# K's parts by parity, stores on GpSimd's queue, and the local layers' buffers in the long convolution's operand

## The chip, the cores and the metric

The kernel runs on the 8 cores of one Trainium2 chip; cores 0 to 3 lie on one die, 4 to 7 on the other. Each core computes one stretch of the tokens of one of the two sequences, and no core waits for another. Each has its own TensorE (PE), VectorE (DVE), ScalarE (ACT), GpSimd (POOL) and SyncE (SP), and 16 DMA engines. SP and ACT issue transfers from queues of their own; in the kernel before, GpSimd issues none. The metric is the device time of the slowest core in microseconds (us): 1713.95 us, median of 3 runs from 1713.34 to 1722.56.

## The reference, cut to what matters

Two blocks work on x (2 sequences, 2048 tokens, 256 channels); `mod` holds shifts, scales and gates computed from a condition.

```python
h = layernorm(x) * (1 + ca) + sa
Q, K, V = h @ Wq.T + bq, h @ Wk.T + bk, h @ Wv.T + bv        # 16 heads of 16
scores = (g * (Q Wcross) K^T + (1 - g) * Q (M K)^T) / 4       # causal, softmax
x = x + ga * (softmax(scores) V @ Wo.T + bo)
x = x + gb * ffn0(layernorm(x) * (1 + cb) + sb)               # 256 to 1024 (gated), twice 1024 to 1024, to 256
# second block
u = shortconv(h @ w_in + b_in); x0, x1, v = split(u)
v = v * x1
out = (longconv(v, k) + v * filt_bias) * x0 @ w_out + b_out   # k: 1024 taps for each channel
x = x + ga * out
y = layernorm(x) * (1 + cb) + sb
for l in range(2):                                            # local layers, window 128, 8 heads of 64
    y = y + local_attention(shift(y) @ wqkv[l]) @ wo[l]
    y = y + gated_ffn(layernorm(shift(y)) @ w1[l]) @ w2[l]
x = x + gb * y
```

## The kernel before, in words

The program is a row of stages, each a block (`nc.Block`) at whose end all engines meet: setup, projection of the first attention (`attn0_project`), its scores (`attn0_scores`), its output (`attn0_out`), the feed-forward net (`ffn0`), the long convolution (`conv_inputs`, `long_conv`, `conv_out`) and two local layers (`attn1`, a layer norm, `ffn1`). The order on each engine is the order in which the code is written. In the scores PE's own order comes from a planner, `order()`, with costs in ns; it counts 3900 ns (`TURNED`) from a head's row maxima, read by DVE, to the first score that uses them.

**Projection.** The 2048 tokens go in 4 tiles of 512. For each, PE computes K, V and Q (line 535 to 537), ACT and DVE leave each of K and Q in two parts, a high one (HI) and a rest (LO), in `parts` (line 701, 741, 711, 759), and SP stores these to DRAM, in `qk_parts`: 4 issues of 512 KB a tile (line 660). Behind each tile's stores SP waits until they have landed, and then loads head 0's rows of this tile (`Stacks.load`, line 602 to 607) ahead of the next tile's stores.

**Stacks.** For each head the scores use two tiles: QS, 128 partitions by 2048, and KS, 128 by 1024. Half 0 (partitions 0 to 63) holds the even blocks of 128 keys in KS, half 1 the odd ones. In each half QS has Q HI twice (32 rows), then Q LO (16 rows); KS has K HI, K LO and K HI. So one half of one head takes five loads: Q HI read twice into 32 rows (256 KB, line 602), three of K (64 KB each, line 605), in which every other block of 128 of a DRAM row is taken, so in pieces of 512 bytes, and Q LO (128 KB, line 607). Then there are rows of constants (line 615 to 617), and 2 rows of the head's maxima.

**Scores.** QS and KS of 4 heads lie in a ring. A first pass (PE line 1084, DVE line 1029) finds each query's maximum; DVE, GpSimd (`split`, line 1000 to 1003), PE and DVE (`mrow`, line 1024) turn the maxima into rows, and SP sends these into QS (`maxima`, line 963). A second pass (PE line 1107, ACT's exp line 1059) computes the exponentials, and PE sums the values (line 1123). SP's queue in this stage: head 0's last tile, the loads and constants of heads 1, 2 and 3, the maxima of head 0, and then for each head h the maxima of head h+1, the loads of head h+4 (once head h is done with its stacks) and four stores of head h's output (line 984). ACT's queue has head 0's last tile of half 1.

**Long convolution and local layers.** `R` (256 channels by `NJ` columns in every partition) is the operand that `long_conv` multiplies with strips of the filter; nothing reads it afterwards. `conv_out` loads its weights (line 1750 to 1752) and then the convolution's result (line 1755), and PE multiplies. The local layers allocate their buffers behind it: SP issues the loads of the first layer's weights and tables (line 2373 to 2377) in the layer norm `ln3`, whose end waits for the tables, DVE then builds `masks` (line 2394 to 2398), and `attn1` starts. The weights of each `ffn1` and of the second layer's attention are loaded in the layer norm ahead of that `ffn1`.

Of the kernel before, what the change touches and what calls it, by code (L numbers as in the profile page):

```python
# [32 lines left out]
P = 128  # L33
D = 256
# [86 lines left out]
class Core:  # L121


    def __init__(self, nc, stack, io):
# [18 lines left out]
        self.qk_parts = dram("qk_parts", [2, 2, D, S])  # L143
# [422 lines left out]
def attn0_project_weights(core, st):  # L566
    io = core.io
    square = [P, DC, D]
    return Weights(core, st, "a0p_", [
# [50 lines left out]
def attn0_project(core, H, VV, W, pad_row, one_rows, stacks):  # L620
# [5 lines left out]
    parts_out = [core.sem(f"a0p_parts_out{b}") for b in range(2)]  # L626
# [12 lines left out]
    with ExitStack() as st:  # L639
# [10 lines left out]
        with nc.Block() as block:  # L650

            @block.sync
            def _(sp):
                sp.dma_start(pad[:], io["pad_keys"]).then_inc(pad_in, 16)
                for u in range(ALL.n):
                    for w, x in ((1, KI), (0, QI)):
                        sp.wait_ge(bank_read, AT[u, x] + 1)
                        for part in range(N_PARTS):
                            dst = core.qk_parts[w, part].rearrange("(c p) s -> p c s", p=P)[:, :, ALL.at(u)]
                            sp.dma_start(dst, parts[u % 2][:, w, part].bitcast(F32)).then_inc(parts_out[u % 2], 16)  # L660
# [1946 lines left out]
```

## Time and profile before

| | |
|---|---|
| profiled execution: time / span of the slowest core (2) | 1719.25 / 1717.5 us |
| spans of cores 0 to 7 | 1713.1, 1715.6, 1717.5, 1715.8, 1716.0, 1710.4, 1707.7, 1692.5 us |
| busy share of the span: PE, PEld, DVE, ACT, POOL | 85, 61, 55, 39, 2% |
| DMA of core 2 | 101.16 MB, mean 59 GB/s |
| granted clock of PE, mean of core 2 | 0.921 |

The profile gives for every engine what it executed, and for its idle time what ended it. PE is matmul, PEld the weight load that overlaps it; "SPq" rows are issues of transfers, and an issue takes the time that the queue's sequencer spent on it, not the transfer's. The columns DMA share and GB/s count the 16 DMA engines together: 0.06 is one engine busy all the time. The granted clock is 1.0 at 2.4 GHz and 0.5 at 1.2 GHz. All times are of core 2.

### The profile page before, as it was taken

How to read it: one execution, taken by the hardware profiler on the slowest of the kernel's cores; microseconds unless marked ns; L12 is line 12 of the kernel's file. 1: busy time of each engine (PE TensorE's matmuls, PEld its weight loads, DVE VectorE, ACT ScalarE, POOL GpSimd, SP SyncE). 2: the span in 40 equal slices, each digit the busy share in tenths (PEclk: the TensorE clock that was granted, in tenths of full speed). 3: DMA queues.
4: the chain of work that ended last, by engine and by line, in shares of the span. 5: the costliest groups of instructions: out<-in, count | busy, mean ns of one | idle time of the engine just before them, and what ended most of it. 6: DMA issues, size and time to landing. Idle time of an engine off the chain costs nothing. (4 is left out here: it accounts for less than half of the span.)

```text
span 1717.5 us, 31627 instructions; the slowest of 8 cores (1692.5 to 1717.5 us)
## 1 busy us (share of the span) xinstructions
PE 1464.0 (85%) x13140; PEld 1040.6 (61%) x13140; DVE 952.5 (55%) x1920; ACT 661.9 (39%) x1267; POOL 30.0 (2%) x98
## 2 busy tenths in 40 slices
PE   6644999999999965899998999987886689788977
PEld 2532444444444352799997999945784345475547
DVE  5534788887788415954439534285311355455546
ACT  3410666666666613211102111157332245534552
POOL 2100000000000000000000000000000000000000
PEclk9865899999999968999999999999998699989998
DMA  6252012121210021222112112020494200110010
GB/s 176 91 178 74 22 45 56 41 60 41 56 46 26 8 66 43 65 71 62 50 37 62 62 62 62 2 76 1 126 227 100 91 1 1 57 47 1 1 52 16
DMA packets 86723, 101.16 MB, mean 59 GB/s; under 512 B 13552, under 2 KB 70288, under 8 KB 84915
## 3 DMA queue, kind: packets, MB, share of 16 engines
q1 hardware_dynamic: 81756, 97.39, 19.9%
q10 hardware_dynamic: 4856, 2.27, 0.5%
q8 instruction: 72, 1.18, 0.3%
q14 instruction: 39, 0.32, 0.1%
HBM read 85.75 MB, written 13.20 MB: 58 GB/s over the span
## 5 line engine op out<-in xcount | busy, mean ns | idle before, releaser
L1029 DVE TENSOR_REDUCE a0s_mx<-PS 128x1 f32<-128x512 f32 (+3 forms) x688 | 350.2, 563 | 98.2 <-PE PS L1084 91.6
L1059 ACT ACTIVATE a0s_PT<-PS 128x1024 f32<-128x1024 f32 (+1 forms) x208 | 201.4, 993 | 141.2 <-PE PS L1107 137.2
L1084 PE MATMUL PS<-a0s_KS,a0s_QS 49*128 49x512 f32 (+3 forms) x688 | 219.5, 435 | 24.0 <-PEq L650 22.1
L1123 PE MATMUL PS<-a0s_PT,a0s_VU 128*17 128x384 f32 (+3 forms) x1856 | 192.8, 431 | 0.5 <-ACT a0s_PT L1059 0.5
L1107 PE MATMUL PS<-a0s_QS,a0s_KS 51*128 51x512 f32 (+3 forms) x640 | 164.5, 422 | 25.9 <-DMA a0s_QS<-a0s_mrow 23.9
L1084 PEld LDWEIGHTS PS<-a0s_KS,a0s_QS 49*128 49x128 f32 x688 | 116.9, 202 | 94.2 <-DVE a0s_mx L1029 55.1
L1364 PE MATMUL PS<-f_B,f_w_hi 128*128 128x424 f32 x384 | 138.4, 361 | 22.3 <-DVE f_B L529 13.9
L1405 ACT ACTIVATE f_tmp<-PS,f_sh 128x424 f32<-128x424 f32 x64 | 39.4, 616 | 258.5 <-PE PS L1366 253.4
L1365 PE MATMUL PS<-f_B,f_w_hi 128*128 128x424 f32 x384 | 137.2, 357 | 0.0
L1366 PE MATMUL PS<-f_B,f_w_lo 128*128 128x424 f32 x384 | 137.1, 357 | 0.0
L1365 PE MATMUL PS<-f_A,f_w_hi 128*128 128x424 f32 x320 | 113.4, 354 | 0.0
L1364 PE MATMUL PS<-f_A,f_w_hi 128*128 128x424 f32 x320 | 113.4, 354 | 0.0
L1366 PE MATMUL PS<-f_A,f_w_lo 128*128 128x424 f32 x320 | 113.3, 354 | 0.0
L1107 PEld LDWEIGHTS PS<-a0s_QS,a0s_KS 51*128 51x128 f32 x640 | 89.6, 196 | 35.3 <-DMA a0s_QS<-a0s_mrow 24.9
L1706 PE MATMUL PS<-strip,lc_R 128*16 128x48 f32 x4608 | 82.5, 239 | 11.6 <-DMA strip<-kpad 7.8
L1364 PEld LDWEIGHTS PS<-f_B,f_w_hi 128*128 128x128 f32 x384 | 72.9, 190 | 29.7 <-issue 25.6
L1706 PEld LDWEIGHTS PS<-strip,lc_R 128*16 128x16 f32 x4608 | 78.1, 106 | 16.0 <-issue 15.1
L1082 PEld LDWEIGHTS PS<-above,lower 64*128 64x128 bf16 x448 | 25.4, 96 | 86.5 <-DVE a0s_mx L1029 77.1
L1366 PEld LDWEIGHTS PS<-f_B,f_w_lo 128*128 128x128 f32 x384 | 72.8, 190 | 2.0
L1365 PEld LDWEIGHTS PS<-f_B,f_w_hi 128*128 128x128 f32 x384 | 72.9, 190 | 1.7
L1082 PE MATMUL PS<-above,lower 64*128 64x128 bf16 x448 | 66.5, 231 | 8.2 <-DVE a0s_mx L1029 8.2
L527 DVE CAST f_A<-f_tmp 128x424 fp32r<-128x424 f32 x64 | 24.4, 381 | 86.6 <-ACT f_tmp L1405 85.5
(259 smaller groups left out, 2408.4 us busy)
## 6 DMA issues: line engine op xcount, KB each, us to landing
strip<-kpad SPq DMA_DIRECT2D x32, 600.0 KB, 6.9
f_raw<-in_h SPq DMA_DIRECT2D x32, 512.0 KB, 3.5
qk_parts<-a0p_parts SPq DMA_DIRECT2D x16, 512.0 KB, 4.3
a0s_QS<-qk_parts SPq DMA_DIRECT2D x30, 256.0 KB
a0s_KS<-qk_parts SPq DMA_DIRECT2D x90, 64.0 KB
f_raw<-in_w SPq DMA_DIRECT2D x16, 256.0 KB, 2.6
a0s_QS<-qk_parts SPq DMA_DIRECT2D x30, 128.0 KB
a_wqkv<-in_wqkv SPq DMA_DIRECT2D x2, 1536.0 KB
```

The costliest lines, as they stand in the source:

```text
L527: nc.vector.tensor_copy(hi, x).then_inc(sem, 1)
L1029: nc.vector.tensor_reduce(mx[h % 2][:, q, 2 * j + half:2 * j + half + 1], ps[:, 0:width(q, j, half)], AX_X, ALU.max).then_inc(p1_read, 1)
L1059: nc.scalar.activation(pt[:, :, lo:(qc + 1) * T0], PS[:, at:at + 2, lo - qc * T0:T0], ACT.Exp).then_inc(exp_done, 1)
L1082: nc.tensor.matmul(ps[:, w - P:w], core.lower2[tile(half, HALF), part], core.above2[tile(half, HALF), part], start=(part == 0), stop=True, ...
L1084: nc.tensor.matmul(ps[:, 0:w], QS[h % RING][tile(half, STK), q * P:(q + 1) * P], KS[h % RING][tile(half, STK), j * T0:j * T0 + w], start=n ...
L1107: nc.tensor.matmul(ps, KS[h % RING][tile(half, AUG), m * P:(m + 1) * P], QS[h % RING][tile(half, AUG), lo:(qc + 1) * T0], start=not diag, ...
L1123: mm = nc.tensor.matmul(PS[32 * g:32 * g + HD0 + 1, OB, i0 * P:T0], VU[h % RING][:, kt], probs[:, g, i0:], start=(kt == 0), stop=(kt >= ends),
L1364: nc.tensor.matmul(out, w_hi, x_hi[:, k, cols(t)], start=(k == 0), stop=False)
L1365: nc.tensor.matmul(out, w_hi, x_lo[:, k, cols(t)], start=False, stop=False)
L1366: mm = nc.tensor.matmul(out, w_lo, x_hi[:, k, cols(t)], start=False, stop=(k == n_k - 1))
L1405: nc.scalar.activation(tmp[p % TMP][:], PS[:, DENSE_BANK + i % 4, 0:T], ACT.Gelu, scale=sh[:, c.o:c.o + 1]).then_inc(gelu_s, 1)
L1706: mm = nc.tensor.matmul(PS[32 * q:32 * q + NI, b, i * OW:(i + 1) * OW], Rs[b][:, c, j0:j0 + NI], strips.buf[b][:, c, r:r + OW, lag], start ...
```

## The change

**K by parity.** `qk_parts` becomes `q_parts` and `k_parts`; the latter holds the even blocks of 128 keys in one half and the odd ones in the other. ACT and DVE leave K's parts in this order already in `parts` (DVE's LO part in 4 instructions of 256 columns where there were 2 of 512). K's stores become 4 of 256 KB a tile with pieces of 1 KB, Q's stay 2 of 512 KB. A stack's load is now four transfers: Q HI twice, K HI twice (32 whole rows, 128 KB), K LO (64 KB), Q LO.

**Order of SP's queue.** In the projection head 0's loads of a tile stand behind the next tile's stores. `LAID` = 2 tiles are loaded there; tiles 2 and 3, all of head 1, and the constants of heads 1 and 2 are issued at the opening of the scores by SP (half 0) and ACT (half 1) side by side. SP then loads head 2, sends head 0's maxima, and loads head 3 behind them.

**Stores.** The outputs' stores go to GpSimd's queue: head h's behind `split(h + 1)`.

**Arena.** `R` and the local layers' buffers are views of one buffer, `arena`. The local layers' first loads, memsets and masks move into `conv_out`, its own weights are loaded in `long_conv`, and the weights of `ffn1` and of the next layer's attention are issued in `attn1`. The layer norms have no loads any more. Both `ffn1` share their weights' buffers.

The diff, cut:

```diff
+LAID = 2
...
-        by_parity = lambda ap: ap.rearrange("r (e two c) -> two r e c", two=2, c=P)[half]
...
+        twice = lambda ap: ap.broadcast_to([2, *ap.shape[1:]])
+        queue.dma_start(qs[at:at + 2 * HD0, first:end].bitcast(F32), twice(q[HI:HI + 1, rows, first:end])).then_inc(done, 16)
+        queue.dma_start(ks[at + HD0:at + 3 * HD0, blocks].bitcast(F32), twice(k[HI:HI + 1, half, rows, blocks])).then_inc(done, 16)
+        queue.dma_start(ks[at:at + HD0, blocks].bitcast(F32), k[LO, half, rows, blocks]).then_inc(done, 16)
         queue.dma_start(qs[at + 2 * HD0:at + 3 * HD0, first:end].bitcast(F32), q[LO, rows, first:end]).then_inc(done, 16)
...
+                    elif u <= LAID:
+
+                        sp.wait_ge(k_out[(u - 1) % 2], 64 * ((u - 1) // 2 + 1))
+                        sp.wait_ge(q_out[(u - 1) % 2], 32 * ((u - 1) // 2 + 1))
                         for half in range(2):
-                            stacks.load(sp, 0, half, stacks.first_in[u], u * T0, (u + 1) * T0)
+                            stacks.load(sp, 0, half, stacks.first_in[u - 1], (u - 1) * T0, u * T0)
...
+                            op = nc.scalar.activation(k_by_block(parts[b][:, 1, HI, c]), by_block(bank((u, x), c)), ACT.Identity, bias=bk[:, c:c + 1])
...
+            def opening(queue, half):
+
+                for u in range(LAID, ALL.n):
+                    stacks.load(queue, 0, half, stacks.first_in[u], u * T0, (u + 1) * T0)
+                stacks.load(queue, 1, half, stack_in[1])
+                for p in (1, 2):
+                    stacks.constants(queue, p, half, pad_row, one_rows)
...
-                    for half in range(2):
-                        stacks.load(sp, h, half, stack_in[h % RING])
-                        stacks.constants(sp, h, half, pad_row, one_rows)
+                opening(sp, 0)
+                stacks.load(sp, 2, 0, stack_in[2])
+                stacks.load(sp, 2, 1, stack_in[2])
                 maxima(0)
+                for half in range(2):
+                    stacks.constants(sp, 3, half, pad_row, one_rows)
+                    stacks.load(sp, 3, half, stack_in[3])
...
+                def store(h):
+
+                    pool.wait_ge(o_sb, h + 1)
+                    for g in range(4):
...
+                        pool.dma_start(dst[:, i0:], src[:, i0:]).then_inc(o_out[h % 2], 16)
+
                 for h in range(RING):
                     unpack(h)
                 for h in range(NH0):
                     split(h)
+                    if h >= 1:
+                        store(h - 1)
...
+                opening(act, 1)
...
-def long_conv(core, R, strips):
+def long_conv(core, R, strips, ahead):
...
+                ahead.start(sp)
...
                     sp.dma_start(yc[u][:], src).then_inc(y_in[u], 16)
+                local.load(sp)
+
+            @block.gpsimd
+            def _(pool):
+                local.clear(pool)
...
+                local.mask(dve)
...
+            def next_weights(sp):
+                self.ffn_w[layer].start(sp)
+                if layer + 1 < DEPTH:
+                    self.attn_w[layer + 1].start(sp)
...
+        arena = Arena(core, stack, D * NJ)
+        R = arena.all[:].rearrange("p (d j) -> p d j", d=D)
+        local = Local(core, arena)
```

Three places of the order show what moved. Behind a name stand partitions by elements of the destination; "waits" names semaphores.

SP at the end of the projection, before: from head 0's loads of tile 2 to the stage's end.

```order
L602 DMA a0s_QS<-qk_parts 32x1x512 [waits a0p_parts_out0]
L605 DMA a0s_KS<-qk_parts 16x2x128 x3
L607 DMA a0s_QS<-qk_parts 16x512
L602 DMA a0s_QS<-qk_parts 32x1x512
L605 DMA a0s_KS<-qk_parts 16x2x128 x3
L607 DMA a0s_QS<-qk_parts 16x512
L660 DMA qk_parts<-a0p_parts 128x2x512 [waits a0p_bank_read]
L660 DMA qk_parts<-a0p_parts 128x2x512
L660 DMA qk_parts<-a0p_parts 128x2x512 [waits a0p_bank_read]
L660 DMA qk_parts<-a0p_parts 128x2x512
L650 UNCONDITIONAL_BRANCH [waits a0p_parts_out1]
L956 UNCONDITIONAL_BRANCH [waits barrier_Pool_Activation_PE_DVE_SP_release]
```

The same place now: from head 0's loads of tile 1.

```order
L629 DMA a0s_KS<-k_parts 16x256
L630 DMA a0s_QS<-q_parts 16x512
L627 DMA a0s_QS<-q_parts 32x1x512
L628 DMA a0s_KS<-k_parts 32x1x256
L629 DMA a0s_KS<-k_parts 16x256
L630 DMA a0s_QS<-q_parts 16x512
L689 DMA k_parts<-a0p_parts 128x2x256 [waits a0p_bank_read]
L689 DMA k_parts<-a0p_parts 128x2x256 x3
L693 DMA q_parts<-a0p_parts 128x2x512 [waits a0p_bank_read]
L693 DMA q_parts<-a0p_parts 128x2x512
L678 UNCONDITIONAL_BRANCH [waits a0p_k_out1,a0p_q_out1,a0p_q_out0,a0p_k_out0]
L1004 UNCONDITIONAL_BRANCH [waits barrier_Pool_Activation_PE_DVE_SP_release]
```

The stores of the last tile (line 660, now 689 and 693) stood behind a wait for tile 2's stores and their ten loads; now the eight loads of tile 1 stand there, whose wait is for a tile stored long before. Tile 2's loads are gone from the stage.

SP around head 0's maxima (line 963, now 1011) in the scores, before:

```order
L602 DMA a0s_QS<-qk_parts 32x1x2048
L605 DMA a0s_KS<-qk_parts 16x8x128 x3
L607 DMA a0s_QS<-qk_parts 16x2048
L615 DMA a0s_KS<-pad_row 1x8x128
L616 DMA a0s_KS<-one_rows 2x1024
L617 DMA a0s_QS<-one_rows 1x2x1024
L963 DMA a0s_QS<-a0s_mrow 2x16x128 [waits a0s_m_sb]
L963 DMA a0s_QS<-a0s_mrow 2x16x128
L963 DMA a0s_QS<-a0s_mrow 2x16x128 [waits a0s_m_sb]
L963 DMA a0s_QS<-a0s_mrow 2x16x128
L602 DMA a0s_QS<-qk_parts 32x1x2048 [waits a0s_pv_done]
L605 DMA a0s_KS<-qk_parts 16x8x128 x3
```

and now, from the second half of head 2's load:

```order
L627 DMA a0s_QS<-q_parts 32x1x2048
L628 DMA a0s_KS<-k_parts 32x1x1024
L629 DMA a0s_KS<-k_parts 16x1024
L630 DMA a0s_QS<-q_parts 16x2048
L1011 DMA a0s_QS<-a0s_mrow 2x16x128 [waits a0s_m_sb]
L1011 DMA a0s_QS<-a0s_mrow 2x16x128
L638 DMA a0s_KS<-pad_row 1x8x128
L639 DMA a0s_KS<-one_rows 2x1024
L640 DMA a0s_QS<-one_rows 1x2x1024
L627 DMA a0s_QS<-q_parts 32x1x2048
L628 DMA a0s_KS<-k_parts 32x1x1024
L629 DMA a0s_KS<-k_parts 16x1024
```

The maxima stood behind heads 1, 2 and 3, of which SP issued all; they now stand behind tiles 2 and 3 of head 0, half of head 1, and head 2. Head 3's load is behind them.

GpSimd in the scores, before, from head 1's `split`:

```order
L1000 CAST a0s_coarse<-a0s_neg 128x16 [waits a0s_neg]
L1002 CAST a0s_mparts<-a0s_coarse 128x16 [waits a0s_coarse]
L1003 TENSOR_TENSOR a0s_mparts<-a0s_neg,a0s_coarse 128x16
L1000 CAST a0s_coarse<-a0s_neg 128x16 [waits a0s_p1_ps0,a0s_neg]
L1002 CAST a0s_mparts<-a0s_coarse 128x16 [waits a0s_coarse]
L1003 TENSOR_TENSOR a0s_mparts<-a0s_neg,a0s_coarse 128x16
L992 COPY a0s_VU<-VV 128x272 [waits a0s_pv_done]
L1000 CAST a0s_coarse<-a0s_neg 128x16 [waits a0s_p1_ps0,a0s_neg]
```

and now:

```order
L1041 CAST a0s_coarse<-a0s_neg 128x16 [waits a0s_neg]
L1043 CAST a0s_mparts<-a0s_coarse 128x16 [waits a0s_coarse]
L1044 TENSOR_TENSOR a0s_mparts<-a0s_neg,a0s_coarse 128x16
L1053 DMA o_dram<-a0s_O 17x3x128 [waits a0s_o_sb]
L1053 DMA o_dram<-a0s_O 17x3x128
L1053 DMA o_dram<-a0s_O 68x1x128 x2
L1041 CAST a0s_coarse<-a0s_neg 128x16 [waits a0s_p1_ps0,a0s_neg]
L1043 CAST a0s_mparts<-a0s_coarse 128x16 [waits a0s_coarse]
L1044 TENSOR_TENSOR a0s_mparts<-a0s_neg,a0s_coarse 128x16
L1053 DMA o_dram<-a0s_O 17x3x128 [waits a0s_o_sb]
L1053 DMA o_dram<-a0s_O 17x3x128
L1053 DMA o_dram<-a0s_O 68x1x128 x2
```

Four stores (line 1053) and their wait for ACT's copy stand between one head's `split` and the next one's.

## Rows read from the trace of the kernel before

**Rows 1.** Waits of core 2, whole span: engine, line, releaser, total us, times, longest

```profile
PE PS L1107 <- DMA a0s_QS<-a0s_mrow: 23.9, 4, 22.8
...
PE PS L1084 <- PEq L650: 22.1, 1, 22.1
...
DVE Y L2370 <- DMA tab<-in_tables: 8.2, 1, 8.2
```

**Rows 2.** Timeline, PE around the projection's end: start, us, instruction, idle before

```profile
95.55 0.39 PE L537 MATMUL PS<-a0p_H_hi,a0p_w_lo 128*128 128x512 f32 x1
...
118.01 0.44 PE L1084 MATMUL PS<-a0s_KS,a0s_QS 49*128 49x128 f32 x1 [22.07 <-PEq L650]
```

**Rows 3.** Timeline, SP queue, projection: issues, with what stands between them

```profile
79.38 0.64 SPq L602 DMA_DIRECT2D a0s_QS<-qk_parts  x1
...
84.72 3.16 SPq L660 DMA_DIRECT2D qk_parts<-a0p_parts  x4
...
93.05 0.59 SPq L602 DMA_DIRECT2D a0s_QS<-qk_parts  x1
...
110.29 3.15 SPq L660 DMA_DIRECT2D qk_parts<-a0p_parts  x4
```

**Rows 4.** Timeline, SP queue, opening of the scores: two of its issues

```profile
154.84 0.61 SPq L602 DMA_DIRECT2D a0s_QS<-qk_parts  x1
...
155.50 4.71 SPq L605 DMA_DIRECT2D a0s_KS<-qk_parts  x3
...
162.95 35.27 SPq L963 DMA_DIRECT2D a0s_QS<-a0s_mrow  x4
```

**Rows 5.** Row maxima: form and first start (line 1024), and PE when they landed

```profile
L1024 DVE CAST a0s_mrow<-PS x5: 269/278/279, 146.2 to 279.1; 32x128 fp32r<-32x128 f32 x5
...
173.10 0.58 PE L1107 MATMUL PS<-a0s_QS,a0s_KS 51*128 51x256 f32 x2 [22.82 <-DMA a0s_QS<-a0s_mrow]
```

**Rows 6.** Windows: from:to, us, busy of PE PEld DVE ACT POOL, PEclk, DMA share, GB/s

```profile
110.00:118.00 8.00, 0.00 (x0) 0.02 (x1) 0.09 (x2) 0.00 (x0) 0.15 (x1) 0.50 0.76 276
...
166.00:168.00 2.00, 0.00 (x0) 0.00 (x0) 0.00 (x0) 0.00 (x0) 0.00 (x0) 0.50 0.12 49
...
205.00:213.00 8.00, 7.51 (x64) 4.01 (x67) 6.70 (x14) 6.58 (x10) 0.00 (x0) 1.00 0.38 93
...
213.00:222.00 9.00, 9.00 (x94) 3.71 (x86) 7.56 (x15) 6.49 (x10) 0.93 (x4) 1.00 0.13 50
...
222.00:229.00 7.00, 6.97 (x85) 3.74 (x81) 5.91 (x12) 3.17 (x8) 0.00 (x0) 1.00 0.08 24
...
229.00:232.00 3.00, 2.74 (x24) 1.37 (x24) 2.13 (x6) 1.51 (x2) 0.00 (x0) 1.00 0.00 0
```

**Rows 7.** Timeline, SP queue, head 1's second pass

```profile
204.97 0.62 SPq L602 DMA_DIRECT2D a0s_QS<-qk_parts  x1
...
211.39 12.41 SPq L984 DMA_DIRECT2D o_dram<-a0s_O  x4
...
224.10 2.00 SPq L963 DMA_DIRECT2D a0s_QS<-a0s_mrow  x2
```

**Rows 8.** Timeline, SP queue, last head's stores and the next stage

```profile
610.39 2.87 SPq L984 DMA_DIRECT2D o_dram<-a0s_O  x4
...
618.65 0.59 SPq L1158 DMA_DIRECT2D a0o_sums<-o_dram  x1
```

**Rows 9.** Timeline, output projection, layer norm and first attention of the local layers

```profile
1311.45 0.94 SPq L1755 DMA_DIRECT2D co_yc<-y_dram  x2
...
1315.19 1.15 DVE L1764 SCALAR_TENSOR_TENSOR co_z<-VB,co_fb,co_yc 128x384 f32<-128x384 f32 x2 [1.15 <-DMA co_yc<-y_dram]
...
1328.69 0.35 SPq L2373 DMA_DIRECT2D pads<-in_local_pads  x1
...
1339.15 0.87 DVE L454 TENSOR_SCALAR Y<-ln_xc,mod 128x384 f32<-128x384 f32 x2
...
1348.27 0.23 DVE L2370 TENSOR_SCALAR Y<-Y,ll_edge_keep 128x2 f32<-128x2 f32 x1 [8.25 <-DMA tab<-in_tables]
...
1351.35 2.90 PE L1991 MATMUL PS<-Y,a_wqkv 128*128 128x384 f32 x4 [14.55 <-PEq L479]
```

**Rows 10.** Timeline, ACT, start of the first local feed-forward

```profile
1503.32 0.62 ACT L2282 CAST f_w_hi<-f_w 128x512 fp32r<-128x512 f32 x1 [0.73 <-DMA f_b<-in_l_b]
```

More of the change, by code:

```diff
@@ L15 @@
 import itertools
+import math
 from contextlib import ExitStack
@@ L625, in attn0_project @@
         core.sem("a0p_" + n) for n in names.split())
-    parts_out = [core.sem(f"a0p_parts_out{b}") for b in range(2)]
+    k_out, q_out = ([core.sem(f"a0p_{n}_out{b}") for b in range(2)] for n in "kq")
+    of_parity = lambda half: slice(half * T0 // 2, (half + 1) * T0 // 2)
+    blocks = lambda ap: ap.rearrange("p (e c) -> p e c", c=P)
+    k_by_block = lambda ap: ap.rearrange("p (two e c) -> p e two c", two=2, c=P)
+    by_block = lambda ap: ap.rearrange("p (e two c) -> p e two c", two=2, c=P)
     h_hi, h_lo, w_hi, w_lo = (core.sem("a0p_" + n) for n in "h_hi h_lo w_hi w_lo".split())
@@ L655, in _ @@
                 for u in range(ALL.n):
[L656 to L660, printed above, removed]
+                    own = slice(u * T0 // 2, (u + 1) * T0 // 2)
+                    sp.wait_ge(bank_read, AT[u, KI] + 1)
+                    for part in range(N_PARTS):
+                        for half in range(2):
+                            dst = core.k_parts[part, half].rearrange("(c p) s -> p c s", p=P)[:, :, own]
+                            sp.dma_start(dst, parts[u % 2][:, 1, part, :, of_parity(half)].bitcast(F32)).then_inc(k_out[u % 2], 16)
+                    sp.wait_ge(bank_read, AT[u, QI] + 1)
+                    for part in range(N_PARTS):
+                        dst = core.q_parts[part].rearrange("(c p) s -> p c s", p=P)[:, :, ALL.at(u)]
+                        sp.dma_start(dst, parts[u % 2][:, 0, part].bitcast(F32)).then_inc(q_out[u % 2], 16)
                     if u == 0:
@@ L1730, in _, with conv_out @@
                 act.wait_ge(y_out, 16 * QUADS * PARTS)
-def conv_out(core, VB, X0):
+def conv_out(core, VB, X0, W, local):
     nc, io, PS, X = core.nc, core.io, core.PS, core.X
     T = CONV.w
-    w_in, gbo_s, z_s, o_ps, o_sb, x_done = (core.sem("co_" + n) for n in "w_in gbo z o_ps o_sb x_done".split())
+    gbo_s, z_s, o_ps, o_sb, x_done = (core.sem("co_" + n) for n in "gbo z o_ps o_sb x_done".split())
     y_in = [core.sem(f"co_y_in{b}") for b in range(2)]
@@ L1774, in _ @@
             def _(pe):
-                pe.wait_ge(w_in, 48)
+                pe.wait_ge(W.loaded, W.all)
                 for u in range(CONV.n):
@@ L1872, in attn1_weights, with attn1 @@
         ("headsum", [P, 2], [(WHOLE, io["headsum"])])])
-def attn1(core, layer, Y, Yn, W, tab, masks, zero_edge):
+def attn1(core, layer, Y, Yn, W, tab, masks, zero_edge, sync_work):
     nc, io, PS = core.nc, core.io, core.PS
@@ L2198, in _, with ffn1_weights, shared @@
                 dve.wait_ge(edge_s, 1)
[L2201 removed]
+def ffn1_weights(core, place):
     io = core.io
[L2203 removed]
+    buffers = {}
+    def shared(name, shape):
+        if name[3:] not in buffers:
+            buffers[name[3:]] = place(name[3:], shape)
+        return buffers[name[3:]]
+    return [Weights(core, shared, f"f1{layer}_", [
         ("w1", [P, DC, 2 * HID], [(WHOLE, by_chunk(io["l_w1"][layer]))]), ("w2", [P, HC, D], [(WHOLE, io["l_w2"][layer])]),
[L2205 removed]
+        ("b1", [P, 2, HC], [(WHOLE, io["l_b1"][layer])]), ("b2", [P, DC], [(WHOLE, io["l_b2"][layer])])]) for layer in range(DEPTH)]
 def ffn1(core, layer, Y, H, W, zero_edge):
@@ L2413, in local_layers @@
                               lambda c, u: H[:, c, u * tiles.w:(u + 1) * tiles.w],
-                              lambda c: lgb[:, layer, 0, c:c + 1], lambda c: lgb[:, layer, 1, c:c + 1], W,
-                              attn_w[layer + 1].start if layer + 1 < DEPTH else None)
-                    ffn1(core, layer, dst, H, W, zero_edge)
+                              lambda c: lgb[:, layer, 0, c:c + 1], lambda c: lgb[:, layer, 1, c:c + 1], None)
+                    ffn1(core, layer, dst, H, W, self.zero_edge)
 def program(nc, io):
@@ L2461, in program @@
                     conv_inputs(core, H, VB, X0, R, W, strips)
-                long_conv(core, R, strips)
-                conv_out(core, VB, X0)
-        local_layers(core)
+                long_conv(core, R, strips, out_w)
+                conv_out(core, VB, X0, out_w, local)
+        local.run()
 def columns(v):
```

193 lines of the change are left out of this document (106 added, 87 removed).

## The prediction

> **What bounds the kernel now.** I read the waits of the slowest core first, then the timelines of PE and of SP's queue around the two longest, then the windows with the DMA columns, and last the local layers. Two waits of PE stand alone and follow each other [rows 1]: 22.1 us from the projection's last product (95.55) to the scores' first (118.01) [rows 2], and 22.8 us until head 0's maxima have landed in QS, at 173.1 [rows 5]. Everything behind PE shifts with them, since the stages meet at barriers.
>
> The first is SP's doing: it stores a tile, waits for the landing, issues head 0's loads of this tile, and only then stores the next. Tile 1's stores are issued at 84.72, its loads at 93.05, tile 3's stores at 110.29 [rows 3]: (110.29 - 84.72) / 2 = 12.8 us a tile, and PE had its last product at 95.55 [rows 2].
>
> The second has two parts. The maxima were ready at 146.2 [rows 5]; SP came to them at 162.95, behind three heads' loads, one of whose K triples took 4.71 us to issue [rows 4]; and they landed 10 us later. What they landed behind is in the windows: at 166 to 168 the DMA share is 0.12 at 49 GB/s, which is two of sixteen engines, nothing else moving [rows 6]. Head 4's load shows the same alone: issued from 205.0 to 211.4 [rows 7], share 0.38 until 213 and then 0.13 at 50 GB/s until 222 [rows 6]. Two engines carry one kind of load: by its size (512 KB a head, 10.5 us at 50 GB/s) the Q HI load, which reads 16 rows twice into 32. So the opening is bounded by two engines more than by the queue's issues, and they need 222 - 205 = 17.0 us for a head, 15.8 with the start (1.2) taken off, in a row of loads. Check: tile 3 (5 us) and three heads (47.4) from 118.0 give 171.6 with the start, and the trace has 173.1.
>
> **The projection's end.** SP is free of the constants at 79.38. Then six stores at 3.16 / 4 = 0.79 us are 4.7 us, and eight loads at (84.72 - 79.38) / 10 = 0.53 us [rows 3] are 4.3; three sets of stores and two of loads end at 79.4 + 14.1 + 8.6 = 102.1. Before, the last issue ended at 113.44 and PE began 4.6 us later, which gives 106.7. By the transfers: a tile's 2 MB took the 7.7 us from 110.29 to 118.0, of which some 2 are start and landing, so 5.6 in a row [rows 3, 6]; the two busy engines carry three of these and two tiles' loads (5 us each with K on them, below): 80.6 + 16.8 + 10 = 107.4, and 1.9 to the barrier. I take 109.3, a gain of 8.7. The K parts' two extra DVE instructions a tile lie under PE's products and cost nothing; uncovered they are some 0.2 us each.
>
> **The opening.** K HI is now loaded like Q HI, 16 rows read twice into 32, so I put it on the same two engines: 256 KB a head at 50 GB/s is 5.2 us more; the four small loads that go held about 1 us of their time. A head costs 15.8 + 4.2 = 20.0 us in a row. Tiles 2 and 3 of head 0 (192 KB each on the two engines, 3.9 us, and the rest) are 5 us each. SP's and ACT's queues issue faster, but share these engines, and head 0's maxima go out behind head 2: 109.3 + 1.2 + 10 + 20 + 20 + 1.2 for the maxima = 161.7, against 173.1. Both waits together give 11.4 us, and not the 45 that they show.
> Bounds: if K HI is spread over all engines, a head is 15.3 and a tile 4: 150.3, a gain of 22.8. If the maxima waited for no load, PE's own order would bind: it had its other work done at 173.10 - 22.82 = 150.3 [rows 5], now 8.7 earlier, 141.6, a gain of 31.5. On the other side 24 us a head and 6 a tile give 171.7, a gain of 1.4. I take the value nearest to the row of the like load.
> The Trainium skill, "DMA: Bandwidth & Descriptors", section on why a DMA increments its semaphore by 16, says that a transfer runs on as many engines, up to 16, as divide the slowest dimension of both sides, the lowest-numbered ones. By that rule a row pair read twice has 2, the same 2 for Q and K, and the maxima's 2 rows too; the share of 0.12 to 0.13 agrees. It speaks against this change: it halves K's requests but concentrates them.
>
> **The steady heads.** Before, head 4's load ran from 205.0 to 222, the outputs' stores (share 0.08, 24 GB/s, one engine) to 229, and the maxima issued at 224.1 [rows 6, 7] landed among them; PE waited at most 23.9 - 22.8 = 1.1 us for maxima in all later heads [rows 1]. Now the load takes 17.0 + 4.2 = 21.2 us, to 226.2, the stores are on another queue, and the maxima land at about 227.5. The limit is the 229 of before, so a load may take 22.8 us, and I cost this at 0, with 0 to 12 us in the range: each us above 22.8 counts for 12 loads. GpSimd's stores stand between two `split`s. SP's four issues took 2.87 us [rows 8]; the trace shows no issue by GpSimd. Head 0 is done with its stacks by 205.0 and the next maxima go out at 224.1 [rows 7]; its output is copied soon after the one, and the next `split` lies just before the other, so 15 us or more stand free, and even 3.5 us an issue hides. At the end nothing hides them: the last stores took 618.65 - 610.39 = 8.3 us to the next stage [rows 8]. Spread over more engines they gain up to 4, issued slowly they lose up to 5; I take 0.
> The same page puts the first byte of a transfer issued by GpSimd at about 1 us and that of SP's at 0.6; by that the end would be 0.4 us later, which changes nothing; no row here shows it.
>
> **The local layers.** `conv_out` had the convolution's result at 1315.19, issued at 1311.45 behind three weight loads of 1.4 us [rows 9]: 1.4 gained. The layer norm's last DVE work ends at 1339.15 + 0.87 = 1340.0; then come 8.25 us for the tables, the masks, and PE starts at 1351.35 [rows 9]. The loads are now issued at about 1311 instead of 1328.69, so what landed at 1348.2 lands at about 1330.5, 9 us ahead of need, and the masks stand in DVE's wait for PE and ACT in `conv_out`. What is left behind 1340.0 is the edge (0.23) and some 0.7 to the barrier: PE starts at 1340.95, 10.4 gained. The late thing next is the norm itself. The convolution's result is ahead of these loads in the queue, so they don't delay it. In the first `ffn1` ACT's 0.73 for weights [rows 10] and about 0.5 of SP's issues in the norm go: 1.2. The second has no such wait. Sum 13.0.
>
> **Sum.** 11.4 + 0 + 0 + 13.0 = 24.4 us. From the profiled execution's 1719.25 that is 1694.9; the median shown is 5.3 lower, 1713.95, which gives 1689.5.
>
> **Rivals.**
> 1. K HI is not on two engines, or the maxima don't stand behind head 2. For it: the old K loads of 16 rows used many engines (share 0.38 while they ran). Against it: the new one has Q HI's form. Opening 22.8 to 31.5: 1678 to 1669.
> 2. Two engines become the bound of every head. For it: 21.2 of the 22.8 us are taken, and pieces of 4 KB may run less well than 8 KB ones. Against it: the stores have left. It decides from 22.8 us a load; the gain of 24.4 is used up from 22.8 + 24.4 / 12 = 24.8 us, and at 26 us a load it is 12 x 3.2 = 38 us, 1714 - 24 + 38 = 1728, slower. The maxima would then be what PE waits for before each head.
> 3. Only half of it comes: the transfers of the projection's end bind so that the scores start no earlier and the opening's backlog eats the rest (gain 1.4 or less), or the local loads come too late: 1713.95 - 13.0 = 1701, or 1713.95 - 11.4 = 1702.5.
>
> **Numbers.** Forecast 0.62 (own range 1680 to 1699), rival 1 0.17, rival 2 0.08, rival 3 0.13. A measurement of this kernel can tell about 0.5%, 8.6 us. Faster by more: the forecast, rival 1 and most of rival 3, 0.87; within it: the rest of 3 and half of 2, 0.09; slower: 0.04. The range is 1670 to 1703: it leaves out rival 2, the far end of rival 1 and a part of 3, together under 0.2.
>
> **What the new profile would show.** Scores' first product at 109 (107 to 112); head 0's second pass at 161.7 with a wait for the maxima still in front of it, of about 20 us; about 50 GB/s at a share of 0.12 while it lasts, and 21 us from the first issue to the quiet of a steady head's load; no wait of over 1 us for maxima later; no wait for tables, PE in `attn1` about 1 us behind the norm. Wrong: a second pass before 150 or after 172, maxima waited for in each head, or GpSimd late with a `split`.

## The result and the profile after

The changed kernel takes 1697.72 us (median of 5 runs), the kernel before, timed beside it, 1718.17. The ratio is 0.987, 95% interval 0.9848 to 0.9893, and leaves out the executions in which the cores of one die ran at a lower clock than the others: on 1713.95 us a gain of 22.3 us, from 18.3 to 26.1; forecast were 24.4. The profiled execution has 1693.21 us and a span of 1691.4 on core 6, the slowest; the rows below are again of core 2 (span 1683.5), for a like-for-like reading. Slowest cores alone mislead by some us, so this table gives means over the 8 cores, worked out from the traces of one profiled execution of each kernel (us; "opening" is from the scores' first product to the start of head 0's second pass; "steady heads" from there to the last copy of the outputs; "end" from there to PE's first product of the next stage; "norm to attn1" from the first of `ln3`'s products of squares, line 435, now 458, to the first of `attn1`; a start is meant each time).

| kernel | scores' first product | rows of head 0 ready, behind it | opening | steady heads | end | norm to `attn1` |
|---|---|---|---|---|---|---|
| before | 118.8 | 28.3 | 55.4 | 435.3 | 8.9 | 16.2 |
| after | 108.1 | 36.3 | 51.0 | 434.6 | 10.4 | 7.6 |
| local half alone | 119.3 | 28.1 | 55.0 | 434.6 | 8.9 | 7.6 |
| attention half alone | 107.3 | 36.5 | 51.1 | 434.4 | 10.3 | 15.2 |
| K HI by two transfers | 107.8 | 30.8 | 42.9 | 434.3 | 10.3 | 7.8 |
| Q HI by two transfers | 108.9 | 29.4 | 34.1 | 433.5 | 10.4 | 7.6 |
| both by two | 108.5 | 26.7 | 30.3 | 434.7 | 10.3 | 7.7 |

What PE waits for in the opening of the changed kernel, 104 to 160 us (engine, line, releaser: total, times, longest):

```profile
PE PS L1139 <- PEq L678: 12.4, 1, 12.4
PE PS L1162 <- DMA a0s_QS<-a0s_mrow: 11.0, 1, 11.0
PE PS L1139 <- DMA a0s_QS<-one_rows: 6.7, 1, 6.7
PE PS L1139 <- DMA a0s_QS<-q_parts: 2.3, 1, 2.3
```

These answer [rows 1]: 22.1 us has become 12.4, and the 22.8 us for the maxima have become three waits that sum to 20.0. Where they stand, PE's timeline (start, us, instruction, idle before):

```profile
91.69 0.39 PE L560 MATMUL PS<-a0p_H_hi,a0p_w_lo 128*128 128x512 f32 x1
104.47 0.44 PE L1139 MATMUL PS<-a0s_KS,a0s_QS 49*128 49x128 f32 x1 [12.40 <-PEq L678]
...
136.20 0.47 PE L1139 MATMUL PS<-a0s_KS,a0s_QS 49*128 49x128 f32 x1 [6.72 <-DMA a0s_QS<-one_rows]
...
138.97 0.47 PE L1147 MATMUL PS<-ident,a0s_mparts 128*128 128x128 f32 x1
...
154.74 0.58 PE L1162 MATMUL PS<-a0s_QS,a0s_KS 51*128 51x256 f32 x2 [11.04 <-DMA a0s_QS<-a0s_mrow]
```

Against [rows 2, 5]: the scores begin 13.5 us earlier on this core and the second pass 18.4. The row at 136.20 is new. It is head 1's first pass, waiting for head 1's stack (the name is that of its last transfer), and on PE it stands ahead of the product that turns head 0's maxima (line 1147). So head 0's rows came late for want of head 1's load. SP's queue (issues):

```profile
94.58 2.09 SPq L689 DMA_DIRECT2D k_parts<-a0p_parts  x4
96.72 1.43 SPq L693 DMA_DIRECT2D q_parts<-a0p_parts  x2
104.29 0.60 SPq L627 DMA_DIRECT2D a0s_QS<-q_parts  x1
...
139.88 1.31 SPq L1011 DMA_DIRECT2D a0s_QS<-a0s_mrow  x2
...
186.07 0.61 SPq L627 DMA_DIRECT2D a0s_QS<-q_parts  x1
...
205.22 1.31 SPq L1011 DMA_DIRECT2D a0s_QS<-a0s_mrow  x2
```

The maxima are issued as soon as they are ready (139.88), and land at 154.7, since head 2 is in front of them on the engines. The windows (from:to, us, busy of PE, PEld, DVE, ACT, POOL, PEclk, DMA share, GB/s) show that nothing else moves meanwhile, and how close a steady head's load comes to its limit:

```profile
144.00:148.00 4.00, 0.00 (x0) 0.00 (x0) 0.44 (x2) 0.00 (x0) 0.00 (x0) 0.50 0.13 53
...
198.00:202.00 4.00, 4.00 (x45) 1.85 (x37) 3.72 (x8) 2.92 (x5) 0.27 (x2) 1.00 0.13 50
...
208.00:209.00 1.00, 1.00 (x11) 0.34 (x10) 1.00 (x3) 0.00 (x0) 0.00 (x0) 1.00 0.10 28
209.00:210.00 1.00, 1.00 (x15) 0.55 (x16) 1.00 (x3) 0.00 (x0) 0.00 (x0) 1.00 0.00 0
```

The load of 186.07 and the maxima of 205.22 are down at about 208.9, and PE takes the next second pass up at 209.7: some 1 us lies between this and a wait in front of every head. In the local layers (start, us, instruction, idle before), against [rows 9]:

```profile
1288.81 0.89 SPq L1816 DMA_DIRECT2D co_yc<-y_dram  x2
...
1294.01 2.21 SPq L2452 DMA_DIRECT2D arena<-in_tables  x1
...
1316.14 0.87 DVE L477 TENSOR_SCALAR arena<-ln_xc,mod 128x384 f32<-128x384 f32 x2
1317.04 0.23 DVE L2479 TENSOR_SCALAR arena<-arena 128x2 f32<-128x2 f32 x1
...
1317.88 2.90 PE L2062 MATMUL PS<-arena 128*128 128x384 f32 x4 [4.09 <-PEq L502]
```

PE starts 0.87 us behind the layer norm's last work (1316.14 + 0.87), where it was 11.3 us; the tables' wait is gone.

### The profile page after: what moved, and what is told of

It reads as the page before. It is cut to its first block and busy times, and to the rows that moved or that the text cites. A ratio compares the mean times of both kernels' runs of the same rounds, so it can differ in the third digit from the quotient of the medians.

```text
span 1691.4 us, 31609 instructions; the slowest of 8 cores (1669.6 to 1691.4 us)
## 1 busy us (share of the span) xinstructions
PE 1465.4 (87%) x13140; PEld 1039.8 (61%) x13140; DVE 952.8 (56%) x1928; ACT 661.0 (39%) x1267; POOL 99.4 (6%) x162
## 5 line engine op out<-in xcount | busy, mean ns | idle before, releaser
L1139 PE MATMUL PS<-a0s_KS,a0s_QS 49*128 49x512 f32 (+3 forms) x688 | 218.8, 435 | 26.0 <-PEq L678 13.5
L1162 PE MATMUL PS<-a0s_QS,a0s_KS 51*128 51x512 f32 (+3 forms) x640 | 164.3, 421 | 11.3 <-DMA a0s_QS<-a0s_mrow 9.3
L1419 PE MATMUL PS<-f_B,f_w_hi 128*128 128x424 f32 x384 | 138.3, 360 | 22.6 <-DVE f_B L552 14.1
L1769 PE MATMUL PS<-strip,lc_R 128*16 128x48 f32 x4608 | 81.6, 238 | 10.4 <-DMA strip<-kpad 7.4
L1053 POOL DMA_DIRECT2D o_dram<-a0s_O x64 | 68.3, 1131 | 184.5 <-ACT a0s_O L1102 184.5
```

Source lines behind the costliest of these rows:

```text
L1053: pool.dma_start(dst[:, i0:], src[:, i0:]).then_inc(o_out[h % 2], 16)
L1139: nc.tensor.matmul(ps[:, 0:w], QS[h % RING][tile(half, STK), q * P:(q + 1) * P], KS[h % RING][tile(half, STK), j * T0:j * T0 + w], start=n ...
L1162: nc.tensor.matmul(ps, KS[h % RING][tile(half, AUG), m * P:(m + 1) * P], QS[h % RING][tile(half, AUG), lo:(qc + 1) * T0], start=not diag, ...
L1419: nc.tensor.matmul(out, w_hi, x_hi[:, k, cols(t)], start=(k == 0), stop=False)
L1769: mm = nc.tensor.matmul(PS[32 * q:32 * q + NI, b, i * OW:(i + 1) * OW], Rs[b][:, c, j0:j0 + NI], strips.buf[b][:, c, r:r + OW, lag], start ...
```

## The experiments

All ratios are to the kernel before, timed on the same chip.

**The two halves apart.** The first run takes only the arena, `Local` and the moved loads of the local layers; the second only the attention's part.

> The kernel before with the second half of the change alone: the arena, the local layers' loads and masks in the output projection of the long convolution, no loads in the layer norms. Theory (the prediction's terms): 13.0 us less than before, ratio 0.9924, of which 10.4 stand between the last work of the first local layer norm and PE's first product (8.4 to 11.9 us before, 1.3 to 1.4 in the changed kernel). Rival: the time saved there is given back later, as by attn1, in which SP now issues the loads of ffn1: ratio 0.997 or more, with attn1 to the end some us longer than before. The two halves touch different stages, so the ratios of this run and of the run with the attention's half alone should multiply to that of the whole change, 0.987.

Measured: 0.9967 (0.9946 to 0.9988), 5.7 us of 1713.95, from 2.1 to 9.3.

> The kernel before with the first half of the change alone: K by parity, the new order of SP's queue, head 0's opening on two queues, the outputs' stores on GpSimd's. Theory: 9 to 13 us less than before, ratio 0.9925 to 0.995, all of it won before head 0's second pass (which starts at about 155 to 160 instead of 173); heads 1 to 15 take as long as before within 3 us. Rival: the steady heads gain as well, 4 us or more between the start of head 0's second pass and the last copy of the outputs, ratio 0.990 or less.

Measured: 0.993 (0.9903 to 0.9958), 12.0 us, from 7.2 to 16.6. All of it is won ahead of the second pass (174.2 to 158.4 in the table's means); the steady heads gain 0.9, the end loses 1.4. The product of both ratios is 0.990; it differs from 0.987 by less than the errors of the three together. Which part of the attention's half (the order of SP's queue, K's new form, the second queue at the opening) won how much was not run apart; the next runs show that K HI's new form by itself costs time in the opening. The local half fell short of 13.0 us. Its trace shows what went: 8.6 us ahead of `attn1`; in the output projection the load of the convolution's result is issued 5.1 us behind the last product of `long_conv` instead of 6.5; ahead of the first `ffn1` 0.5 us. That is 10.5, more than the timing's 5.7. `attn1` itself takes as long as before (138.9 and 139.0 us), so SP's loads there cost nothing.

**Which engines carry the loads.** One or both of the transfers that read 16 rows twice become two transfers of 16 rows each. The edit for both:

```diff
-        queue.dma_start(qs[at:at + 2 * HD0, first:end].bitcast(F32), twice(q[HI:HI + 1, rows, first:end])).then_inc(done, 16)
-        queue.dma_start(ks[at + HD0:at + 3 * HD0, blocks].bitcast(F32), twice(k[HI:HI + 1, half, rows, blocks])).then_inc(done, 16)
+        for copy in (0, 1):
+            queue.dma_start(qs[at + copy * HD0:at + (copy + 1) * HD0, first:end].bitcast(F32), q[HI, rows, first:end]).then_inc(done, 16)
+        for copy in (1, 2):
+            queue.dma_start(ks[at + copy * HD0:at + (copy + 1) * HD0, blocks].bitcast(F32), k[HI, half, rows, blocks]).then_inc(done, 16)
```

> The changed kernel, but K HI is loaded by two transfers of 16 rows each instead of one that reads 16 rows twice. Theory (two engines): the 128 KB of K HI a half leave the two busy engines, so head 0's second pass starts about 8 to 10 us earlier against the scores' first product (41 us behind it instead of 50), with a wait for the maxima of 1 us or less in place of 9.3; ratio to before 0.981 to 0.983. Rival (the opening is bound by PE's own first pass or by the number of issues): the second pass starts within 3 us of where it stands in the changed kernel, ratio 0.986 to 0.989. A second rival: SP's two more issues a load make it later, ratio 0.990.

Measured: 0.983 (0.9806 to 0.9853). The opening is 8.1 us shorter, as the two engines say; but 7.1 us of wait for the maxima were left on core 2, where 1 or less was expected.

> The changed kernel, but both Q HI and K HI are loaded by two transfers of 16 rows each. Theory (two engines): nothing has a backlog on two engines any more, head 0's first pass does not wait for its tiles, its maxima are ready about 28 us behind the scores' first product (35 in the changed kernel, 28.2 in the kernel before) and the second pass starts 5 us later, at 33 to 36 instead of 50; ratio to before 0.977 to 0.980; a head's load in the steady heads is over in about 10 us instead of about 20, which changes nothing there. Rival (PE's first pass at the 1.2 GHz level is what binds, or the transfers' total): within 3 us of the run with K HI alone. Second rival: the denser traffic disturbs the steady heads, ratio over 0.985.

Measured: 0.9778 (0.9751 to 0.9805), 38 us. Rows 26.7 us behind the first product, second pass 3.5 behind them. The waits of [rows 1] for maxima are gone; one trace of them is left, on the weight load. Waits of its core 2 (whole span), then its windows in the opening and in head 1's second pass:

```profile
PE PS L1141 <- PEq L680: 13.6, 1, 13.6
PEld PS L1164 <- DMA a0s_QS<-a0s_mrow: 0.3, 1, 0.3
```
```profile
116.00:132.00 16.00, 14.64 (x46) 8.99 (x45) 14.83 (x30) 1.28 (x1) 0.00 (x0) 0.50 0.94 154
...
178.00:184.00 6.00, 6.00 (x58) 2.71 (x56) 5.16 (x10) 4.41 (x8) 0.00 (x0) 1.00 1.05 86
184.00:186.00 2.00, 2.00 (x20) 0.95 (x21) 1.86 (x4) 1.52 (x2) 0.00 (x0) 1.00 0.12 20
186.00:188.00 2.00, 2.00 (x24) 1.00 (x26) 1.67 (x5) 1.12 (x3) 0.57 (x3) 1.00 0.00 0
```

The share goes from 0.13 to 0.94: all engines work. That is what the Trainium skill states in "DMA: Bandwidth & Descriptors", section on why a DMA increments its semaphore by 16: a slowest dimension of 2 gets two engines, one of 16 gets sixteen; the runs agree. A steady head's load, issued at 171.68, is over at about 185, in 13 us and not the 10 expected.

> The changed kernel, but Q HI alone is loaded by two transfers of 16 rows; K HI is still read twice by one. Theory (two engines): what is left on the two engines is K HI, 256 KB a head or 5.2 us, so nothing is late: rows 27 to 30 us behind the scores' first product and the second pass 3.5 to 5 us behind them, ratio to before 0.977 to 0.980, as with both split. K HI's split was worth 8 us only because Q HI already filled the two engines. Rival (each of the two is worth its own share): the second pass 36 to 40 us behind the first product, ratio 0.981 to 0.983.

Measured: 0.9783 (0.9759 to 0.9808), the same as with both. In the means the opening takes 34.1 us against 30.3. So K HI on two engines costs about 4 us by itself and 8 behind Q HI: the shares don't add, what counts is the queue that they make together.

**The order of SP's queue.** Head 0's maxima ahead of head 2's load:

```diff
+                maxima(0)
                 stacks.load(sp, 2, 0, stack_in[2])
                 stacks.load(sp, 2, 1, stack_in[2])
-                maxima(0)
```

> The changed kernel with head 0's maxima issued ahead of head 2's load instead of behind it. Theory (two engines carry tiles 2 and 3, head 1, head 2 and the maxima one behind the other): the wait of 15 us from the rows' copy to the second pass shrinks to 4 to 6 us, since only head 1 stands ahead; the rows themselves still come about 35 us behind the scores' first product, because PE's first pass of head 1 waits for head 1's load; second pass at 40 us instead of 50, ratio to before 0.980 to 0.983. Rival (it is not the order on the two engines but the maxima's own landing that takes this long): 13 us or more from copy to second pass, ratio 0.986 to 0.988. Second rival: head 2's load, now behind a wait for the maxima, is late for head 2's first pass, which gives the gain back.

Measured: 0.9879 (0.9837 to 0.992), no gain over the changed kernel. The mechanism came as expected: 3.5 us from rows to second pass on all cores, the opening 38.9 us instead of 51.0. And the second rival came with it, in another place than it named: the steady heads take 448.2 us instead of 434.6. Its timelines of SP (issues) and PE, and a window between them (columns as above):

```profile
172.05 1.32 SPq L1011 DMA_DIRECT2D a0s_QS<-a0s_mrow  x2
```
```profile
186.55 1.01 PE L1162 MATMUL PS<-a0s_QS,a0s_KS 51*128 51x256 f32 x4 [9.33 <-DMA a0s_QS<-a0s_mrow]
```
```profile
182.00:186.00 4.00, 0.00 (x0) 0.00 (x0) 0.00 (x0) 0.00 (x0) 0.00 (x0) 0.50 0.12 45
```

Head 1's maxima now stand behind what head 0's had jumped: heads 2 and 3 on the two engines. Giving one small transfer a better place moved the backlog by one head. Less load on the two engines, as in the runs above, removes it.

**The outputs' stores back on SP's queue.** In the changed kernel:

```diff
                             stacks.load(sp, h + RING, half, stack_in[h % RING])
+                    sp.wait_ge(o_sb, h + 1)
+                    for g in range(4):
...
+                        sp.dma_start(dst[:, i0:], src[:, i0:]).then_inc(o_out[h % 2], 16)
```

> The changed kernel with the outputs' four stores back on SP's queue, behind the loads of head h+4 as before the change. Theory (two engines): in the changed kernel a steady head's load was issued at 186.07 and the engines were quiet at about 208.7, maxima included, 1.3 us ahead of the 210.0 at which the next second pass began; the old stores kept one of the engines busy for 7 us (share 0.08 at 24 GB/s). If that engine is one of the same two, load, stores and maxima take about 28 us, the maxima come about 5 us late for each of 12 heads, and the kernel is up to 60 us slower than the changed one: ratio to before 1.00 to 1.025. Rival (the stores run on another engine than the load's two, or at the same time as it): no wait for maxima of over 1 us, ratio 0.985 to 0.990, and the end of the scores is 1 to 2 us shorter.

Measured: 1.0089 (1.0049 to 1.0128): slower than the kernel before. The steady heads take 476.1 us, 41.5 more, 3.5 for each of 12 heads. Waits of its core 2 (whole span), then in one head the copy of the maxima's rows on DVE, SP's issues and PE:

```profile
PE PS L1156 <- DMA a0s_QS<-a0s_mrow: 24.9, 14, 4.1
```
```profile
336.31 0.28 DVE L1073 CAST a0s_mrow<-PS 32x128 fp32r<-32x128 f32 x1 [0.24 <-PE PS L1141]
```
```profile
322.04 17.18 SPq L1033 DMA_DIRECT2D o_dram<-a0s_O  x4
339.26 2.26 SPq L1011 DMA_DIRECT2D a0s_QS<-a0s_mrow  x2
```
```profile
344.65 0.85 PE L1156 MATMUL PS<-a0s_QS,a0s_KS 51*128 51x256 f32 x4 [3.17 <-DMA a0s_QS<-a0s_mrow]
```
```profile
336.00:341.00 5.00, 5.00 (x61) 2.66 (x59) 4.24 (x10) 2.32 (x5) 0.00 (x0) 1.00 0.10 34
341.00:345.00 4.00, 0.83 (x15) 0.61 (x8) 0.87 (x3) 0.00 (x0) 0.00 (x0) 0.98 0.07 21
345.00:349.00 4.00, 4.00 (x24) 1.53 (x20) 1.84 (x4) 1.51 (x2) 0.00 (x0) 0.50 0.00 0
349.00:353.00 4.00, 3.75 (x21) 2.62 (x19) 2.46 (x6) 2.98 (x5) 0.00 (x0) 0.50 0.22 57
353.00:357.00 4.00, 4.00 (x26) 1.10 (x25) 2.66 (x6) 2.06 (x3) 0.00 (x0) 0.74 0.28 78
357.00:361.00 4.00, 4.00 (x39) 1.97 (x37) 3.34 (x8) 3.21 (x5) 0.00 (x0) 1.00 0.15 55
```

The four issues last 17.2 us (12.41 in [rows 7]): SP is held while the engines are behind, and the maxima come late twice: the rows were copied at 336.6, SP came to them 2.7 us later, and they landed another 5.4 us behind that, where the kernel with spread loads has 3.5 us from the copy's start to the second pass. Of the 24.9 us of waits 4.1 stand in the opening and 20.8, in 13 waits, in the steady heads; that is about half of the 41.5, and the windows show what the rest is: behind a wait of 3.2 us PE's granted clock goes from 1.0 to 0.50 and is back at 1.0 from 357 on. Over 240 to 560 us it is 0.90, where the changed kernel has 0.96:

```profile
240.00:560.00 320.00, 299.03 (x2703) 146.28 (x2701) 235.42 (x473) 186.16 (x294) 10.20 (x44) 0.90 0.14 44
```
```profile
240.00:560.00 320.00, 314.10 (x2964) 151.76 (x2961) 259.57 (x520) 208.32 (x327) 62.71 (x95) 0.96 0.17 45
```

The move to GpSimd's queue is thus not a detail: without it this change, with K HI read twice by one transfer, makes the kernel slower.

**The same step where the loads are spread.** Q HI and K HI by two transfers each, the stores on SP's queue:

> The kernel with Q HI and K HI loaded by two transfers each, and the outputs' stores back on SP's queue. Theory (two engines): a head's load is now over in about 10 us, so the stores on SP's queue have room behind it; the steady heads take 434 to 436 us as with the stores on GpSimd's queue, where the same step cost the changed kernel 41 us; at the end of the scores 1 to 2 us are won, since SP issues four stores in 2.9 us and GpSimd in 4.2. Ratio to before 0.976 to 0.979. Rival (stores on SP's queue cost what they cost there for another reason, as by SP's wait for the output): steady heads 20 us longer or more, ratio over 0.988.

Measured: 0.9765 (0.9735 to 0.9796); steady heads 434.4 us, end 8.9 instead of 10.3. The step that cost 41.5 us with two engines busy costs nothing here, and gains 1.4 at the end. The last head's stores, GpSimd's in the changed kernel and SP's here (core 2; start, us, issues):

```profile
589.26 4.23 POOL L1053 DMA_DIRECT2D o_dram<-a0s_O  x4 [17.61 <-ACT a0s_O L1102]
```
```profile
573.58 2.90 SPq L1035 DMA_DIRECT2D o_dram<-a0s_O  x4
```

**The projection's end.** With both loads by two transfers, half 1 of head 0's tiles 0 and 1 goes to GpSimd's queue:

```diff
-                        for half in range(2):
-                            stacks.load(sp, 0, half, stacks.first_in[u - 1], (u - 1) * T0, u * T0)
+                        stacks.load(sp, 0, 0, stacks.first_in[u - 1], (u - 1) * T0, u * T0)
...
+                for u in range(1, LAID + 1):
+                    pool.wait_ge(k_out[(u - 1) % 2], 64 * ((u - 1) // 2 + 1))
+                    pool.wait_ge(q_out[(u - 1) % 2], 32 * ((u - 1) // 2 + 1))
+                    stacks.load(pool, 0, 1, stacks.pool_in[u - 1], (u - 1) * T0, u * T0)
```

> The kernel with Q HI and K HI loaded by two transfers each, and in the projection half 1 of head 0's tiles 0 and 1 is loaded by GpSimd's queue, half 0 by SP's. Theory (the projection's end is bound by the row of SP's issues, of which 12 issues of 5 us a tile are loads): the scores' first product comes 2.5 to 5 us earlier (at 104 to 106 instead of 108.5 in the mean of the cores), ratio to before 0.975 to 0.9765. Rival (the transfers of the stores bind, whose share is 0.97 in the last 4 us ahead of the scores): within 1.5 us, ratio 0.977 to 0.979.

Measured: 0.9776 (0.9729 to 0.9823), which can't be told from the 0.9778 without the step. The traces tell more: the scores' first product at 104.7 in the mean, 3.8 us earlier. Both SP's row and the two engines had a part in the old 108.1. In the means over the cores:

| kernel | SP's last store issued | first product | between them |
|---|---|---|---|
| after | 101.4 | 108.1 | 6.7 |
| both by two | 103.3 | 108.5 | 5.2 |
| both by two, half by GpSimd | 98.9 | 104.7 | 5.9 |

Spreading the loads takes 1.5 us off what follows SP's row, but its eight more issues make the row 1.9 us longer, so that the product stays where it was; taking half of the loads off SP shortens the row by 4.4.

**Both steps together.**

> Both steps together: Q HI and K HI by two transfers each, half 1 of head 0's tiles 0 and 1 loaded by GpSimd's queue in the projection, the outputs' stores on SP's queue. Theory: scores' first product at about 104.7 in the mean of the cores, second pass 30 us later, steady heads 434 to 436, the end of the scores 1 to 2 us shorter: 5 us less than with the loads alone, ratio to before 0.974 to 0.977. Rival: GpSimd's loads in the projection buy nothing in the time of the slowest core, ratio 0.977 to 0.979.

Measured: 0.9721 (0.9689 to 0.9753), 1671.7 us against 1718.3: 48 us faster than the kernel before and clearly faster than the changed one. The ratio lies below the 0.974 to 0.977 expected, whose upper part its interval leaves out; the traces gave what was expected: first product at 105.0, opening 30.3, steady heads 434.3, end 8.9.

**A second look at the local half.** The attention's half with both loads by two transfers, the rest as before:

> The kernel before with the attention's half of the change, Q HI and K HI loaded by two transfers each, and the local layers and the long convolution as before. It is a second measurement of the local half: against the kernel with both halves and the same loads (ratio 0.9778). Theory A (the traces): the waits that go are 8.6 us ahead of attn1, 1.4 in the output projection, about 0.5 ahead of ffn1: ratio 0.984 here. Theory B (the timing of the local half alone, 0.9967): 5.7 us, ratio 0.981. Rival: the prediction's 13.0 us, ratio 0.9855.

Measured: 0.9797 (0.9762 to 0.9832), against 0.9778 with the local half: 3.3 us, too wide to decide between theories by itself (about 8 us either way). A third estimate, 0.993 / 0.987, gives 10 us with 6 either way. Weighted by their errors the three give about 6.4 us, 3.5 to 9. `attn1` starts 8.1 us later behind the layer norm in this trace (15.8 and 7.7).

## Why the prediction came out

**The projection's end: 8.7 forecast, 10.7 in the means.** The first product came at 108.1, where 109.3 stood. The working behind it was off in two places, which cancel. The three sets of six stores took 12.7 us to issue in the means, not 14.1: on core 2 the last set took 2.09 + 1.43 = 3.5, 0.52 each for K's and 0.72 for Q's where [rows 3] had 0.79. The two sets of loads took 10.4, not 8.6, since single issues took up to 1.21 us (core 2, where 0.4 to 0.6 is usual). So SP's row ended at 101.4 where 102.1 stood; core 2, at 98.15, is the earliest. And the bound taken, 107.4 by the two engines, was half of the matter: of the 6.7 us from SP's last store to the product 1.5 go when the loads are spread, the rest moves with SP's row, as the run with half of the loads on GpSimd's queue shows (104.7).

**The opening: 161.7 forecast for the second pass, 159.1 in the means (core 2: 154.7).** Counted from the scores' first product the forecast was 52.4 us, measured 51.0. The backlog was right: head 1 was due 31.2 us behind the first product, and landed at 136.20 - 104.47 = 31.7. Wrong was its shape. Not one wait of 20 us for the maxima, but 11.0 for them, 6.7 for head 1's stack and 2.3 for a tile: the forecast overlooked that head 1's first pass stands on PE ahead of head 0's maxima, and so used "PE's own order" as if no load could delay it. It made no difference to the sum, since the same two engines ended both.

**The steady heads: 0 forecast, 0.7 gained.** The load took from 186.07 to about 207, 21 us against 21.2. The limit of 22.8 was real: the run with SP's stores passes it and loses 41.5 us. Rival 2 was therefore the case right beside this one, and 0.08 was little for it.

**The end of the scores: 0 forecast, 1.5 lost.** It lies within the -5 to 4 given. The term that was mis-sized is GpSimd's issue: 4.23 us for four stores, where SP takes 2.9; with the stores on SP's queue and the loads spread 1.4 of it comes back.

**The local layers: 13.0 forecast, 5.7 (2.1 to 9.3) timed.** This is the step that failed in size. The 10.4 us ahead of `attn1` came out as 10.5 on core 2, but that core's wait was among the longest: over the cores the time from the start of the layer norm's last work to PE's was 6.9 to 11.8 us, 11.8 on core 2, and 8.6 went in the mean. The 1.2 of `ffn1` was 0.5. So the traces give 10.5 us and not 13.0. Between them and the timing's 5.7 to 6.4 some 4 us are open; nothing in `attn1` or behind it grew. One profiled execution may show waits for a load that other executions have shorter (9.9, 9.0 and 9.5 us in the means of the three kernels that still have this wait); that was not tested.

**The sum.** Forecast 24.4, timed 22.3. It is near, but in part by luck, since two errors cancel: the projection and the opening gave 15.2 us in the means where 11.4 stood, the local layers less than 13.0. The two profiled executions differ by 26.0, and 3.0 of that is no part of the change: from its first product to that of `conv_out`, `long_conv` takes 104.3 us in the profile of before, and 101.3 after, 99.7 to 101.6 in every other kernel, the attention's half alone included, which does not touch it.

## What to carry to other kernels

Where PE waits for a small transfer, look at the DMA share while it waits: 0.12 to 0.13 with nothing else moving means that two engines carry the queue, and then the order of the issues gives little (here nothing), but a form of the big transfers that uses more engines does (here Q HI by two transfers, 15 us on top of the 22 that the whole change gained). A change that concentrates load can look harmless by a margin of 1 us that another part of the same change keeps open: measure the parts apart. And read a wait on all cores before costing it.

## What the runs showed of the hardware

- Spread over all engines each engine is slower at the same kind of load: 154 GB/s at a share of 0.94 are 10 GB/s an engine, while the two carried 50 GB/s at 0.13, 25 each. Sixteen engines bring a factor of 3 and not 8 in the opening; a steady head's load takes 13 us instead of 21, at 86 GB/s and a share of 1.05. A share above 1 can't be busy time alone: packets' times overlap there, so an engine's rate worked out from a high share is rough.
- GpSimd's issue depends on the transfer. A load of 16 rows took it 0.49 us, a store 1.06 (4.23 for four), SP 0.42 and 0.72. GpSimd's queue in the projection of the kernel with its loads there (core 2; start, us, issues):

```profile
88.11 0.49 POOL L632 DMA_DIRECT2D a0s_KS<-k_parts  x1
88.59 0.49 POOL L633 DMA_DIRECT2D a0s_QS<-q_parts  x1
```

- An issue by SP is not a fixed cost: behind a backlog the same four stores held SP for 2.9, 12.4 and 17.2 us, and what stood behind them in its queue came late by that much.
- A short wait of PE costs more than itself: above, 3.2 us of waiting is followed by 8 us at 0.50 (1.2 GHz) and 4 more at a mean of 0.74. In the opening, in the kernel with both loads by two transfers PE is busy for 9.8, 8.8, 9.9 and 9.7 of 10 us from 110 on and the clock stays at 0.50 to 0.57; it is at 1.0 from 150 on, in the second pass (core 2, columns as above):

```profile
110.00:120.00 10.00, 9.81 (x37) 6.41 (x35) 8.89 (x21) 0.00 (x0) 1.00 (x3) 0.50 0.61 134
120.00:130.00 10.00, 8.83 (x28) 5.55 (x28) 9.40 (x19) 1.28 (x1) 0.00 (x0) 0.50 0.90 144
130.00:140.00 10.00, 9.93 (x36) 6.00 (x36) 9.40 (x21) 0.00 (x0) 0.61 (x3) 0.50 0.25 32
140.00:150.00 10.00, 9.71 (x59) 5.95 (x58) 7.26 (x16) 6.40 (x9) 0.00 (x0) 0.57 0.82 123
150.00:160.00 10.00, 10.00 (x92) 4.67 (x84) 8.38 (x16) 6.96 (x11) 0.00 (x0) 1.00 0.01 2
```
